# Attention stage of a hybrid layer: how the value product leaves its bank, and in which step it is normalised and projected

## The chip, the cores and the metric

The kernel runs on one core of a Trainium2 chip. The time is the device time of one execution in microseconds. The kernel before was timed three times: median 3178.95 us, from 3177.85 to 3180.24.

## The reference, cut to what matters

A hybrid layer over a sequence of L = 1024 tokens with D = 256 channels, in float32:

```python
x = x + mamba(layernorm(x), ...)
x = x + ffn(layernorm(x), ...)
x = x + attn_b(layernorm(x), Wq, Wk, Wv, Wo)
x = x + ffn(layernorm(x), ...)
```

`ffn` is itself an attention followed by a mixture of 16 experts (each token uses 4), and `attn_b` is an attention alone. So attention is computed three times. Each time it is, with 32 query heads, 8 key and value heads and 64 channels a head:

```python
q, k, v = h @ wq, h @ wk, h @ wv             # (1024, 32*64), (1024, 8*64), (1024, 8*64)
q, k = rope(q, k)                            # four query heads share one k and one v
attn = softmax(where(causal, q @ k.T / 8, -inf))
x = x + (attn @ v).reshape(1024, 2048) @ wo
```

## The kernel before

Stages follow each other behind barriers: the Mamba block, then attention and the expert stage of the first `ffn`, then `attn_b`, then the second `ffn`. The change lies in `attention` (L244 to L642) alone, which is called three times.

**Steps.** The work is cut into 64 steps, one for each pair of a key/value group (8 groups of 4 query heads) and a query tile (8 tiles of 128 rows). `GROUP_TILE` (L232) holds their order: tiles 0 to 3 of group 0, then for every group its tiles 4 to 7 mixed with tiles 0 to 3 of the next one (4, 5, 0, 6, 1, 7, 2, 3), then tiles 4 to 7 of the last group. Tile t looks at t + 1 blocks of 128 keys, so the steps differ in length, and their kinds repeat every eight steps. `spans` writes out the first steps, then runs a hardware loop of three passes over `BODY` = 16 steps, then writes out the rest; `FIRST` is the step at which the loop begins.

**Pipeline.** The order on each engine is the order of the code. In step n an engine handles several (group, tile) pairs at once: scores and exponentials of n, the transposes of the probabilities and most of the value product of n-1, the end of the value product of n-2 and its way out of the bank, the output projection of n-3, the rotation of q and k of n+1 and the projection to q, k, v of n+3. A step has four slots, s = 0 to 3, one for each head of the group:

- TensorE: in every slot the scores of head s (L353, and the causal mask, L355); in slot 0 the transposes of q and k of n+1 (`turn_qk`, L387); in slot 2 the projection of n+3 (`project`, L375); in slot 3 `output`, that is the output projection of n-3 (L403) and the transposes of the rows of reciprocals of n-2. Then, in every slot, transposes of probabilities (`turn`, L421) and the products with v (`values`, L433 with pT_hi and L436 with pT_lo). Two slots share a score bank, so the scores of head 3 wait for the exponential of head 1.
- ScalarE: in slot 0 oT_hi of n-3 (L469) and the copies of q and k out of the shared bank (L476, L479); in slot 1 the copies of the value product of n-2 (L485 to L490); in slot 2 the copy of the projection (L496); in every slot pT_hi (L503), the copy of the transposed probabilities out of their bank, and the exponential (L507). Behind tiles 1 and 5 stand the splits of the next group's weights (L517).
- VectorE: in every slot the maximum (L525); pT_lo (L561), the second part of the split transposed probabilities; the second parts of q and k (L533, L538); in slot 3 the normalisation oT of n-2 (L551) and the sum into the residual of n-3 (L556); in slot 2 the reciprocals of n-1 (L568).
- GpSimd: per step oT_lo of n-3 (L617), the sum of the value product's parts of n-2 (o_packed, L623), the rows of reciprocals of n-2 (rec_rows, L624), then the rotation of n+3 (L599 to L611), and at times the second parts of split weights (L633).
- SyncE: a loop that loads the next group's two weight tiles (L1491) when their buffers are free (L574 to L577).

**Why the product has parts.** Float32 numbers are split into two parts that TensorE takes quickly, and three products of parts make one exact enough product. The value product keeps two of these sums on partitions 0 to 63 and 64 to 127 of one bank (`o_ps`, 128 x 512, four heads of 128 query rows). On the way out they are laid side by side, two heads to 128 partitions, so that o_packed can add main and rest. Each of the four copies moves 64 x 256:

```python
for part in range(2):
    src = o_ps[part * HD:(part + 1) * HD, :].rearrange("p (j x n) -> p j x n", j=PAIRS, x=2)
    for x in range(2):
        ins = a.activation(o_parts[part][x * HD:(x + 1) * HD, :, :], src[:, :, x, :], ACT.Copy)
ins.then_inc(o_evac, 1)
```

The bank is free for the product of n-1 when `o_evac` is signalled (`values` waits for it).

Of the kernel before, what the change touches and what calls it, by code (L numbers as in the profile page):

```python
# [19 lines left out]
ALU = mybir.AluOpType  # L20
# [3 lines left out]
P = 128  # L24
# [211 lines left out]
FIRST = 5  # L236
# [7 lines left out]
def attention(c, h_parts, w, acc):  # L244
# [11 lines left out]
             "at_exp", "at_t", "at_hi", "at_lo", "at_pv", "at_oev", "at_pk", "at_rec", "at_rows", "at_rc", "at_norm",  # L256
             "at_ohi", "at_olo", "at_op", "at_add"]
    (proj_done, raw_done, turned_parts, v_hi_done, rope_done, tq_done, qhi_done, qlo_done, s_done, max_done,
     exp_done, t_done, hi_done, lo_done, pv_done, o_evac, pack_done, rec_done, rows_done, rc_done, norm_done, ohi_done,
# [4 lines left out]
    per_step.update({s: 4 for s in (s_done, max_done, exp_done)})  # L264
    wqkv, wo, rope = w.parts[0], w.parts[1], w.rope
# [3 lines left out]
    with ExitStack() as ctx:  # L269
# [13 lines left out]
        rec = sb("rec", [P, 2, G])  # L283
        rec_rows = sb("rec_rows", [P, G, HD])
        o_parts = [sb(f"o_{part}", [P, PAIRS, P]) for part in ("main", "rest")]
        packed = sb("o_packed", [P, PAIRS, P])
# [33 lines left out]
        def spans(eng, program):  # L320
# [7 lines left out]
            for n in range(FIRST + BODY * loops, STEPS + 3):  # L328
                program(n, None)
# [10 lines left out]
        with nc.Block() as block:  # L340
            @block.tensor
            def _(pe):
# [15 lines left out]
                def shared_free(n, it):  # L358

                    if real(n - 3, it):  # L360
                        pe.wait_ge(norm_done, at(norm_done, n - 3, 1, it))
                    if real(n - 4, it):
                        pe.wait_ge(add_done, at(add_done, n - 4, 1, it))
# [15 lines left out]
                def turn_qk(n, it):  # L379
                    m = n + 1  # L380
                    if real(n - 3, it):
# [8 lines left out]
                def output(n, it):  # L390
# [6 lines left out]
                    m = n - 3  # L397
# [8 lines left out]
                    m = n - 2  # L406
# [32 lines left out]
                def step(n, it):  # L439
                    for s in range(4):  # L440
# [6 lines left out]
                        if s == 3 and (real(n - 3, it) or real(n - 2, it)):  # L447
                            output(n, it)
# [10 lines left out]
            def _(a):  # L459
# [4 lines left out]
                def step(n, it):  # L464
                    for s in range(4):
                        if s == 0 and real(n - 3, it):
                            m = n - 3
# [13 lines left out]
                        if s == 1 and real(n - 2, it):  # L481
                            m = n - 2
                            a.wait_ge(pv_done, at_block(pv_done, last_block(m), it))
                            if real(m - 1, it):
                                a.wait_ge(pack_done, at(pack_done, m - 1, 1, it))  # L485
                            for part in range(2):
                                src = o_ps[part * HD:(part + 1) * HD, :].rearrange("p (j x n) -> p j x n", j=PAIRS, x=2)
                                for x in range(2):
                                    ins = a.activation(o_parts[part][x * HD:(x + 1) * HD, :, :], src[:, :, x, :], ACT.Copy)  # L489
                            ins.then_inc(o_evac, 1)  # L490
# [19 lines left out]
                        if s == 3:  # L510
                            for part, t, freed in ((0, 1, proj_done), (1, 5, op_done)):
# [1149 lines left out]
```

## Time and profile before

| | |
|---|---|
| median of three runs | 3178.95 us |
| the profiled execution | 3183.65 us |
| its span, first to last instruction | 3181.9 us |
| mean granted TensorE clock | 0.929 |
| busy: TensorE / its weight loads | 2769.3 / 2249.7 us |
| busy: VectorE / ScalarE / GpSimd | 2099.8 / 1986.3 / 1373.9 us |
| the three attention stretches | about 412 to 1118, 1439 to 2146, 2165 to 2873 us |

In the profile's names PE is TensorE's matmul, PEld its weight load, DVE VectorE, ACT ScalarE, POOL GpSimd, SP SyncE, and L489 is line 489 of the kernel. Transposes are matmuls with the identity (`ident`). "banks" is the accumulation memory of TensorE. A row in a timeline gives the start and the duration of one instruction or of several equal ones in a row, and in brackets how long its engine had stood idle and what ended that.

### The profile page before, as it was taken

Reading aid. Unit: us, or ns where it says so; the run is one execution under the profiler, and the core shown is the slowest. Engines: PE = TensorE matmul, PEld = TensorE weight load, DVE = VectorE, ACT = ScalarE, POOL = GpSimd, SP = SyncE. Lnnn points to the kernel's source line nnn. Section 1 sums busy time; section 2 is a strip of 40 time slices with the busy share of each in tenths; the row PEclk is TensorE's granted clock in tenths of the full one; section 3 lists DMA queues with packets and bytes.
Section 4 is the critical chain, followed back from the end, with each engine's and each line's share of the span. In section 5 each row is a group of like instructions: output and inputs, shape, how many; then the busy total and the mean of one; then the engine's idle time right before and its main releaser. Section 6 shows DMA issues by size and latency. Waiting matters only on the chain. (4 is left out here: it accounts for less than half of the span.)

```text
span 3181.9 us, 53350 instructions
## 1 busy us (share of the span) xinstructions
PE 2769.3 (87%) x16338; PEld 2249.7 (71%) x16338; DVE 2099.8 (66%) x3886; ACT 1986.3 (62%) x4661; POOL 1373.9 (43%) x2173
## 2 busy tenths in 40 slices
PE   5799879899899879987989989986998989987998
PEld 3466557777777768876777777765777777776887
DVE  5444457777777756665777777765777777775666
ACT  3222158788788733336888878865887888873333
POOL 1456355555555212215555555525555555531221
PEclk9566679999999979997999999997999999997999
DMA  1000000000000011100000000000000000001110
GB/s 48 1 1 0 16 14 9 10 10 9 10 4 1 1 50 50 49 25 17 6 10 10 9 10 4 1 1 29 9 10 10 9 10 5 1 1 50 50 45 28
DMA packets 16234, 50.54 MB, mean 16 GB/s; under 512 B 2016, under 2 KB 4960, under 8 KB 15968
## 3 DMA queue, kind: packets, MB, share of 16 engines
q1 hardware_dynamic: 15968, 47.30, 4.5%
q8 instruction: 129, 2.11, 0.3%
q14 instruction: 137, 1.12, 0.1%
HBM read 46.25 MB, written 1.05 MB: 15 GB/s over the span
## 5 line engine op out<-in xcount | busy, mean ns | idle before, releaser
L561 DVE TENSOR_TENSOR pT_lo<-banks,pT_hi 128x512 fp32r<-128x512 f32 x864 | 575.0, 689 | 377.8 <-ACT pT_hi L503 370.0
L503 ACT ACTIVATE pT_hi<-banks 128x512 fp32r<-128x512 f32 x864 | 493.3, 598 | 268.5 <-PE banks L421 261.2
L525 DVE TENSOR_REDUCE nmax<-banks 128x1 f32<-128x768 f32 (+7 forms) x768 | 576.4, 751 | 124.5 <-PE banks L355 120.3
L421 PE MATMUL banks<-ident,prob 128*128 128x128 f32 x3456 | 517.6, 280 | 110.3 <-DVE pT_lo L561 92.5
L507 ACT ACTIVATE prob<-banks,nmax 128x768 f32<-128x768 f32 (+7 forms) x768 | 570.0, 742 | 68.6 <-DVE nmax L525 68.5
L353 PE MATMUL banks<-kT,qT 128*128 128x512 f32 (+3 forms) x2304 | 572.9, 357 | 45.6 <-ACT prob L507 37.5
L353 PEld LDWEIGHTS banks<-kT,qT 128*128 128x128 f32 x2304 | 412.7, 191 | 145.1 <-ACT prob L507 59.0
L421 PEld LDWEIGHTS banks<-ident,prob 128*128 128x128 f32 x3456 | 381.5, 141 | 183.3 <-DVE pT_lo L561 148.2
L433 PE MATMUL banks<-pT_hi,v 128*128 128x512 f32 x864 | 381.8, 442 | 0.0
L623 POOL TENSOR_TENSOR o_packed<-o_main,o_rest 128x256 f32<-128x256 f32 x192 | 141.2, 735 | 541.2 <-ACT o_rest L489 541.2
L436 PE MATMUL banks<-pT_lo,v 128*128 128x512 f32 x864 | 345.5, 400 | 5.1 <-DVE pT_lo L561 5.0
L913 POOL TENSOR_TENSOR w_lo<-w_raw,w_hi 128x1536 fp32r<-128x1536 f32 x30 | 105.2, 3505 | 406.3 <-ACT w_hi L843 406.3
L599 POOL TENSOR_TENSOR rope_a<-qkv_raw,rope 128x320 f32<-128x320 f32 x192 | 168.2, 876 | 185.6 <-ACT qkv_raw L496 185.6
L617 POOL TENSOR_TENSOR oT_lo<-oT,oT_hi 128x256 fp32r<-128x256 f32 x192 | 140.1, 730 | 233.9 <-ACT oT_hi L469 233.9
L818 PE MATMUL banks<-h_hi,w_hi 128*128 128x512 f32 x512 | 202.2, 395 | 13.9 <-PEq L668 13.9
L533 DVE SCALAR_TENSOR_TENSOR qT<-banks,qT 64x256 fp32r<-64x256 f32 x384 | 162.2, 422 | 68.3 <-ACT kT L479 61.4
L857 ACT ACTIVATE hid_hi<-hid 128x512 fp32r<-128x512 f32 x128 | 80.9, 632 | 197.1 <-DVE hid L878 197.1
L375 PE MATMUL banks<-wqkv_hi,h_hi 128*128 128x384 f32 x384 | 152.9, 398 | 58.0 <-DVE kT L538 32.7
L818 PE MATMUL banks<-h_lo,w_hi 128*128 128x512 f32 x512 | 201.7, 394 | 0.0
L818 PE MATMUL banks<-h_hi,w_lo 128*128 128x512 f32 x512 | 200.8, 392 | 0.0
L436 PEld LDWEIGHTS banks<-pT_lo,v 128*128 128x128 f32 x864 | 165.2, 191 | 33.0 <-DVE pT_lo L561 15.2
L355 PE MATMUL banks<-causal,ident 128*128 128x128 bf16 x768 | 178.4, 232 | 0.0
(194 smaller groups left out, 6079.7 us busy)
## 6 DMA issues: line engine op xcount, KB each, us to landing
w_raw<-in_experts SPq DMA_DIRECT2D x32, 768.0 KB, 4.2
wqkv_raw<-in_ffn_wqkv SPq DMA_DIRECT2D x16, 384.0 KB, 3.0
wo_raw<-in_ffn_wo SPq DMA_DIRECT2D x16, 256.0 KB, 2.7
wqkv_raw<-in_attn_wqkv SPq DMA_DIRECT2D x8, 384.0 KB, 3.0
wo_raw<-in_attn_wo SPq DMA_DIRECT2D x8, 256.0 KB, 2.6
mb_w_in<-in_w_in SPq DMA_DIRECT2D x1, 1344.0 KB, 7.8
x_res<-in_x SPq DMA_DIRECT2D x1, 1024.0 KB, 5.5
rope<-in_ffn_rope SPq DMA_DIRECT2D x2, 512.0 KB, 4.5
```

The lines of the kernel that those rows point to most:

```text
L353: pe.matmul(s_ps[:, lo:hi], qT[n % 2][:, h // 2, h % 2, :], kT[par][:, part, lo:hi], start=part == 0, stop=part == 1 and hi < width)
L355: pe.matmul(s_ps[:, width - P:width], c.ident16[:, :], c.causal16[:, :], start=False, stop=True).then_inc(s_done, 1)
L421: ins = pe.transpose(pt[b % 2][:, h * P:(h + 1) * P], prob[m % 2][:, h, j * P:(j + 1) * P], c.ident[:, :])
L433: pe.matmul(o_ps, V[:, j, 1:3, :].rearrange("p a d -> p (a d)"), pT_hi[:, b % RING, :], start=j == 0, stop=False)
L436: pe.matmul(o_ps, V[:, j, 0:2, :].rearrange("p a d -> p (a d)"), pT_lo[:, b % RING, :], start=False, stop=j == last).then_inc(pv_done, 1)
L503: a.activation(pT_hi[:, b % RING, :], pt[b % 2], ACT.Copy).then_inc(hi_done, 1)
L507: a.activation(prob[n % 2][:, s, 0:width], s_of(s)[:, 0:width], ACT.Exp, bias=nmax[:, s:s + 1], scale=1.0, accum_out=sums[:, n % 2, s:s + ...
L525: v.tensor_reduce(nmax[:, h:h + 1], s_of(h)[:, 0:(tile(n) + 1) * P], AX.X, ALU.max, negate=True).then_inc(max_done, 1)
L533: v.scalar_tensor_tensor(out=qT[m % 2][other, :, x, :], in0=shared[half, 0:2 * P].rearrange("p (j n) -> p j n", j=PAIRS), scalar=float(HD) ...
L561: v.tensor_tensor(pT_lo[:, b % RING, :], pt[b % 2], pT_hi[:, b % RING, :].bitcast(F32), ALU.subtract).then_inc(lo_done, 1)
L599: g.tensor_tensor(ra[:, :, :], src, ax(rope[:, 0, t, :], 5), ALU.mult)
L818: ins = pe.matmul(banks[:, 2 * (unit % 2) + mat, :], W[wp][:, mat, k, m * P:(m + 1) * P], H[hp][:, k, s * 512:(s + 1) * 512], start=n == 0 ...
```

## The change

The four copies of the value product become one copy of the whole bank, 128 x 512, into a new buffer `o_all`. SyncE waits for it and issues four DMA transfers from `o_all` to `o_main` and `o_rest`, 64 partitions by 2 x 128 numbers each (64 KB), which lay the heads side by side; each adds 16 to a new semaphore `crossed`. GpSimd's sum waits for all four (64), and stands at the end of its step, behind the rotation. ScalarE's copy of step n-2 waits for the crossing of n-3 in place of the sum of n-3. The normalisation, its transposes of reciprocals and their rows move from n-2 to n-3, the output projection, its split and its sum into the residual from n-3 to n-4. The loop starts one step later, and one more step is written out at the end. Reciprocals have four buffers instead of two, the parts and their sum two instead of one. The split of the next group's output weights moves from behind tile 5 to behind tile 6, since it waits for an output projection that comes a step later. SyncE's loop over weights becomes part of its steps, behind the transfers of the step.

```diff
-FIRST = 5
+FIRST = 6
...
+    per_step[crossed] = 64
...
-        rec = sb("rec", [P, 2, G])
+        rec = sb("rec", [P, 4, G])
         rec_rows = sb("rec_rows", [P, G, HD])
-        o_parts = [sb(f"o_{part}", [P, PAIRS, P]) for part in ("main", "rest")]
-        packed = sb("o_packed", [P, PAIRS, P])
+        o_all = sb("o_all", [P, PAIRS, 2, P])
+        o_parts = [[sb(f"o_{part}{i}", [P, PAIRS, P]) for part in ("main", "rest")] for i in range(2)]
+        packed = [sb(f"o_packed{i}", [P, PAIRS, P]) for i in range(2)]
...
-            for n in range(FIRST + BODY * loops, STEPS + 3):
+            for n in range(FIRST + BODY * loops, STEPS + 4):
...
                 def shared_free(n, it):
-                    if real(n - 3, it):
-                        pe.wait_ge(norm_done, at(norm_done, n - 3, 1, it))
                     if real(n - 4, it):
-                        pe.wait_ge(add_done, at(add_done, n - 4, 1, it))
+                        pe.wait_ge(norm_done, at(norm_done, n - 4, 1, it))
+                    if real(n - 5, it):
+                        pe.wait_ge(add_done, at(add_done, n - 5, 1, it))
...
                def output(n, it):
...
-                    m = n - 3
+                    m = n - 4
...
-                    m = n - 2
+                    m = n - 3
...
-                        if s == 0 and real(n - 3, it):
-                            m = n - 3
+                        if s == 0 and real(n - 4, it):
+                            m = n - 4
...
                             m = n - 2
                             a.wait_ge(pv_done, at_block(pv_done, last_block(m), it))
                             if real(m - 1, it):
-                                a.wait_ge(pack_done, at(pack_done, m - 1, 1, it))
-                            for part in range(2):
-                                src = o_ps[part * HD:(part + 1) * HD, :].rearrange("p (j x n) -> p j x n", j=PAIRS, x=2)
-                                for x in range(2):
-                                    ins = a.activation(o_parts[part][x * HD:(x + 1) * HD, :, :], src[:, :, x, :], ACT.Copy)
-                            ins.then_inc(o_evac, 1)
+                                a.wait_ge(crossed, at(crossed, m - 1, 64, it))
+                            a.activation(o_all[:, :, :, :].rearrange("p j x n -> p (j x n)"), o_ps, ACT.Copy).then_inc(o_evac, 1)
...
-                            for part, t, freed in ((0, 1, proj_done), (1, 5, op_done)):
+                            for part, t, freed in ((0, 1, proj_done), (1, 6, op_done)):
...
-                        if s == 3 and real(n - 2, it):
-                            m = n - 2
+                        if s == 3 and real(n - 3, it):
+                            m = n - 3
...
-                            v.tensor_tensor(oT[:, :], rec_ps, packed[:, :, :].rearrange("p j n -> p (j n)"),
+                            v.tensor_tensor(oT[:, :], rec_ps, packed[m % 2][:, :, :].rearrange("p j n -> p (j n)"),
                                             ALU.mult).then_inc(norm_done, 1)
-                        if s == 3 and real(n - 3, it):
-                            m = n - 3
+                        if s == 3 and real(n - 4, it):
+                            m = n - 4
...
-                            v.reciprocal(rec[:, m % 2, :], sums[:, m % 2, :]).then_inc(rec_done, 1)
+                            v.reciprocal(rec[:, m % 4, :], sums[:, m % 2, :]).then_inc(rec_done, 1)
...
-                with sp.Fori(0, HKV - 1, 1) as it:
-                    for part in range(2):
-                        sp.wait_ge(w.lo_done[part], count(w.lo_done[part], 1, (it, 1)))
-                        w.load(sp, part, bass.ds(it * P + P, P))
+                def step(n, it):
+                    if real(n - 2, it):
+                        m = n - 2
+                        sp.wait_ge(o_evac, at(o_evac, m, 1, it))
+                        for part in range(2):
+                            for x in range(2):
+                                sp.dma_start(o_parts[m % 2][part][x * HD:(x + 1) * HD, :, :],
+                                             o_all[part * HD:(part + 1) * HD, :, x, :]).then_inc(crossed, 16)
+                    for part, ahead in ((0, 10), (1, 7)):
+                        grp = (n + ahead) // 8
+                        if (n + ahead) % 8 == 0 and 1 <= grp < HKV:
+                            sp.wait_ge(w.lo_done[part], w.at(w.lo_done[part], grp - 1, 1, it))
+                            w.load(sp, part, slice(grp * P, (grp + 1) * P) if it is None
+                                   else bass.ds(it * (2 * P) + grp * P, P))
+                spans(sp, step)
...
                 def step(n, it):
                     if real(n - 3, it):
-                        m = n - 3
+                        g.wait_ge(rec_done, at(rec_done, n - 3, 1, it))
+                    if real(n - 4, it):
+                        m = n - 4
                         g.wait_ge(ohi_done, at(ohi_done, m, 1, it))
                         g.tensor_tensor(oT_parts[1][:, :], oT[:, :], oT_parts[0][:, :].bitcast(F32),
                                         ALU.subtract).then_inc(olo_done, 1)
+                    if real(n - 3, it):
+                        g.tensor_copy(rec_rows[:, :, :], bx(rec[:, (n - 3) % 4, :], HD)).then_inc(rows_done, 1)
+                    if real(n + 3, it):
+                        rotate(n + 3, it)
                     if real(n - 2, it):
                         m = n - 2
-                        g.wait_ge(rec_done, at(rec_done, m, 1, it))
-                        g.wait_ge(o_evac, at(o_evac, m, 1, it))
-                        g.tensor_tensor(packed[:, :, :], o_parts[0][:, :, :], o_parts[1][:, :, :], ALU.add).then_inc(pack_done, 1)
-                        g.tensor_copy(rec_rows[:, :, :], bx(rec[:, m % 2, :], HD)).then_inc(rows_done, 1)
-                    if real(n + 3, it):
-                        rotate(n + 3, it)
-                    for part, t in ((0, 1), (1, 5)):
+                        g.wait_ge(crossed, at(crossed, m, 64, it))
+                        g.tensor_tensor(packed[m % 2][:, :, :], o_parts[m % 2][0][:, :, :], o_parts[m % 2][1][:, :, :],
+                                        ALU.add).then_inc(pack_done, 1)
+                    for part, t in ((0, 1), (1, 6)):
                         grp = split_group(n, t, it)
                         if grp is not None:
 
```

On ScalarE this is the middle of a step of tile 6 in the loop, slots 0 and 1 (at_pv is the end of a block of the value product, at_pk GpSimd's sum, at_cross the landing of the transfers, at_t a transpose of probabilities, at_max a maximum, at_tq the transposes of q and k, at_norm the normalisation). Before:

```order
L469 ACTIVATE oT_hi<-oT 128x256 [waits at_norm]
L476 ACTIVATE qT<-banks 64x2x128 [waits at_tq]
L476 ACTIVATE qT<-banks 64x2x128
L479 ACTIVATE kT<-banks 128x128
L506 REGISTER_ALU
L507 ACTIVATE prob,sums<-banks,nmax 128x896 [waits at_max]
L489 ACTIVATE o_main<-banks 64x256 [waits at_pk,at_pv]
L489 ACTIVATE o_main<-banks 64x256
L489 ACTIVATE o_rest<-banks 64x256 x2
L500 REGISTER_ALU
L503 ACTIVATE pT_hi<-banks 128x512 [waits at_pv,at_t]
```

and now:

```order
L505 ACTIVATE prob,sums<-banks,nmax 128x896 [waits at_max]
L487 REGISTER_ALU [waits at_pv]
L488 ACTIVATE o_all<-banks 128x512 [waits at_cross]
L498 REGISTER_ALU
L500 REGISTER_ALU [waits at_t]
L501 ACTIVATE pT_hi<-banks 128x512 [waits at_pv]
```

Between the first exponential of the step and pT_hi one instruction stands where four stood, and it waits for the transfers of the step before instead of GpSimd's sum of the step before.

On GpSimd this is one step in the loop (at_oev is the last copy of the value product, at_rec the reciprocals, at_ohi oT_hi, at_ev the copy of the projection). Before:

```order
L617 TENSOR_TENSOR oT_lo<-oT,oT_hi 128x256 [waits at_ohi]
L623 TENSOR_TENSOR o_packed<-o_main,o_rest 128x256 [waits at_oev,at_rec]
L624 COPY rec_rows<-rec 128x256
L592 REGISTER_ALU
L599 TENSOR_TENSOR rope_a<-qkv_raw,rope 128x320 [waits at_tq,at_ev]
L600 TENSOR_TENSOR rope_b<-qkv_raw,rope 128x5x32
L601 TENSOR_TENSOR rope_b<-qkv_raw,rope 128x5x32
L603 CAST v<-qkv_raw 128x64
L605 TENSOR_TENSOR qk<-rope_a,rope_b 128x256 [waits at_rab]
L608 TENSOR_TENSOR qk<-rope_a,rope_b 128x128
L611 TENSOR_TENSOR v<-qkv_raw,v 128x64 [waits at_vhi]
```

and now:

```order
L628 TENSOR_TENSOR oT_lo<-oT,oT_hi 128x256 [waits at_ohi,at_rec]
L631 COPY rec_rows<-rec 128x256
L601 REGISTER_ALU
L608 TENSOR_TENSOR rope_a<-qkv_raw,rope 128x320 [waits at_tq,at_ev]
L609 TENSOR_TENSOR rope_b<-qkv_raw,rope 128x5x32
L610 TENSOR_TENSOR rope_b<-qkv_raw,rope 128x5x32
L612 CAST v<-qkv_raw 128x64
L614 TENSOR_TENSOR qk<-rope_a,rope_b 128x256 [waits at_rab]
L617 TENSOR_TENSOR qk<-rope_a,rope_b 128x128
L620 TENSOR_TENSOR v<-qkv_raw,v 128x64 [waits at_vhi]
L636 REGISTER_ALU
L637 TENSOR_TENSOR o_packed<-o_main,o_rest 128x256 [waits at_cross]
```

The sum stood ahead of the rotation and waited for ScalarE; now it stands last and waits for the transfers.

On GpSimd, at the end of an attention, behind the last rotations, before:

```order
L623 TENSOR_TENSOR o_packed<-o_main,o_rest 128x256 [waits at_oev,at_rec]
L624 COPY rec_rows<-rec 128x256
L617 TENSOR_TENSOR oT_lo<-oT,oT_hi 128x256 [waits at_ohi]
L340 UNCONDITIONAL_BRANCH
```

and now:

```order
L637 TENSOR_TENSOR o_packed<-o_main,o_rest 128x256 [waits at_cross]
L628 TENSOR_TENSOR oT_lo<-oT,oT_hi 128x256 [waits at_ohi,at_rec]
L631 COPY rec_rows<-rec 128x256
L628 TENSOR_TENSOR oT_lo<-oT,oT_hi 128x256 [waits at_ohi]
L342 UNCONDITIONAL_BRANCH
```

Behind the last sum stood one copy and one oT_lo, that of the last step; now there stand the oT_lo of the step before the last, the copy and the oT_lo of the last step.

## Rows read from the trace of the kernel before

**Rows 1.** Busy us by stretch: PE, PEld, DVE, ACT, POOL, PEclk, DMA share, GB/s.

```profile
1439.00:2146.00 707.00, 626.10 (x3840) 512.90 (x3840) 493.53 (x927) 554.06 (x1392) 358.61 (x658) 0.98 0.03 8
```

**Rows 2.** Groups by line, whole span: busy us, mean ns | idle before, releaser.

```profile
L489 ACT ACTIVATE o_rest<-banks 64x256 f32<-64x256 f32 x384 | 145.7, 379 | 4.4
L489 ACT ACTIVATE o_main<-banks 64x256 f32<-64x256 f32 x384 | 143.4, 373 | 6.4 <-PE banks L436 4.2
...
L623 POOL TENSOR_TENSOR o_packed<-o_main,o_rest 128x256 f32<-128x256 f32 x192 | 141.2, 735 | 541.2 <-ACT o_rest L489 541.2
...
L624 POOL COPY rec_rows<-rec 128x256 f32<-128x256 f32 x192 | 76.5, 398 | 0.0
...
L203 ACT ACTIVATE mb_hT<-banks 128x512 f32<-128x512 f32 x4 | 2.4, 597 | 9.4 <-PE banks L218 9.4
```

**Rows 3.** Timeline of a tile 6 step: start us, duration us, instruction [idle before].

```profile
1775.14 1.08 DVE L525 TENSOR_REDUCE nmax<-banks 128x1 f32<-128x896 f32 x1
...
1776.47 0.60 ACT L503 ACTIVATE pT_hi<-banks 128x512 fp32r<-128x512 f32 x1
...
1776.96 1.00 ACT L507 ACTIVATE prob<-banks,nmax 128x896 f32<-128x896 f32 x1
...
1777.10 0.69 DVE L561 TENSOR_TENSOR pT_lo<-banks,pT_hi 128x512 fp32r<-128x512 f32 x1 [0.88 <-ACT pT_hi L503]
...
1777.84 0.50 PE L436 MATMUL banks<-pT_lo,v 128*128 128x512 f32 x1 [0.22 <-DVE pT_lo L561]
...
1778.18 1.00 PE L353 MATMUL banks<-kT,qT 128*128 128x512 f32 x4
```

**Rows 4.** Timeline of a tile 7 step.

```profile
1800.10 0.23 PE L355 MATMUL banks<-causal,ident 128*128 128x128 bf16 x1
...
1800.60 1.20 DVE L525 TENSOR_REDUCE nmax<-banks 128x1 f32<-128x1024 f32 x1
...
1802.04 0.41 DVE L556 TENSOR_TENSOR x_res<-x_res,banks 128x256 f32<-128x256 f32 x1
...
1802.55 0.52 PE L387 MATMUL banks<-ident,qk 128*128 128x128 f32 x3 [0.35 <-issue]
```

**Rows 5.** Timeline, steps of tiles 5 (weight split), 1 and 3.

```profile
1761.60 0.63 ACT L517 ACTIVATE wo_hi<-wo_raw 128x512 fp32r<-128x512 f32 x1
...
1786.26 1.29 DVE L561 TENSOR_TENSOR pT_lo<-banks,pT_hi 128x512 fp32r<-128x512 f32 x2 [0.16 <-ACT pT_hi L503]
...
1819.45 0.41 PE L375 MATMUL banks<-wqkv_hi,h_hi 128*128 128x384 f32 x1 [0.54 <-DVE kT L538]
```

**Rows 6.** Timeline, end of the middle attention stretch.

```profile
2132.28 1.25 PE L421 MATMUL banks<-ident,prob 128*128 128x128 f32 x8 [1.68 <-DVE pT_lo L561]
...
2139.30 0.77 ACT L489 ACTIVATE o_main<-banks 64x256 f32<-64x256 f32 x2 [1.12 <-PE banks L436]
...
2144.40 0.55 PE L403 MATMUL banks<-wo_hi,oT_hi 128*128 128x256 f32 x1 [1.86 <-POOL oT_lo L617]
...
2146.06 0.42 DVE L556 TENSOR_TENSOR x_res<-x_res,banks 128x256 f32<-128x256 f32 x1 [2.72 <-PE banks L403]
```

**Rows 7.** SyncE's issues in the timeline; then issues: KB each, median us to landing.

```profile
391.85 0.43 SPq L1491 DMA_DIRECT2D wqkv_raw<-in_ffn_wqkv  x1
392.32 0.42 SPq L1491 DMA_DIRECT2D wo_raw<-in_ffn_wo  x1
...
wqkv_raw<-in_attn_wqkv SPq DMA_DIRECT2D x8, 384.0 KB, 3.0
...
wo_raw<-in_attn_wo SPq DMA_DIRECT2D x8, 256.0 KB, 2.6
...
mb_w_out<-in_w_out SPq DMA_DIRECT2D x1, 512.0 KB, 8.9
```

**Rows 8.** Timeline: GpSimd behind the rotation (tile 6 step), first use on TensorE.

```profile
1781.89 0.73 POOL L617 TENSOR_TENSOR oT_lo<-oT,oT_hi 128x256 fp32r<-128x256 f32 x1
...
1789.60 0.36 PE L403 MATMUL banks<-wo_hi,oT_hi 128*128 128x256 f32 x1
```

More of the change, by code:

```diff
@@ L255, in attention @@
     names = ["at_proj", "at_ev", "at_rab", "at_vhi", "at_rope", "at_tq", "at_qhi", "at_qlo", "at_s", "at_max",
-             "at_exp", "at_t", "at_hi", "at_lo", "at_pv", "at_oev", "at_pk", "at_rec", "at_rows", "at_rc", "at_norm",
+             "at_exp", "at_t", "at_hi", "at_lo", "at_pv", "at_oev", "at_cross", "at_pk", "at_rec", "at_rows", "at_rc", "at_norm",
              "at_ohi", "at_olo", "at_op", "at_add"]
     (proj_done, raw_done, turned_parts, v_hi_done, rope_done, tq_done, qhi_done, qlo_done, s_done, max_done,
-     exp_done, t_done, hi_done, lo_done, pv_done, o_evac, pack_done, rec_done, rows_done, rc_done, norm_done, ohi_done,
+     exp_done, t_done, hi_done, lo_done, pv_done, o_evac, crossed, pack_done, rec_done, rows_done, rc_done, norm_done, ohi_done,
      olo_done, op_done, add_done) = (c.sem(x) for x in names)
@@ L380, in turn_qk @@
                     m = n + 1
-                    if real(n - 3, it):
+                    if real(n - 4, it):
                         shared_free(n, it)
@@ L446, in step @@
                             project(n, it)
-                        if s == 3 and (real(n - 3, it) or real(n - 2, it)):
+                        if s == 3 and (real(n - 4, it) or real(n - 3, it)):
                             output(n, it)
@@ L614, in step @@
                     if real(n - 3, it):
-                        m = n - 3
+                        g.wait_ge(rec_done, at(rec_done, n - 3, 1, it))
+                    if real(n - 4, it):
+                        m = n - 4
                         g.wait_ge(ohi_done, at(ohi_done, m, 1, it))
```

## The prediction, made before the changed kernel was run

> **What bounds the kernel now.** I read in this order: the busy times of the three attention stretches, the groups by line, the timelines of one group of eight steps engine by engine, and the timeline of a stretch's end. The change touches the attention function alone. It runs three times, and each of its stretches lasts some 707 us and holds 64 steps, so a step lasts 11.0 us on average. In such a stretch TensorE is busy 626 us, ScalarE 554, VectorE 494 and GpSimd 359 [rows 1]: nobody is full, the four engines hand work round. A saving on one of them therefore counts only at the places where another one stands still for it. The groups show what is shortened: the value product leaves its bank in four ScalarE copies of 373 and 379 ns [rows 2], 1.50 us in every step, in slot 1, ahead of the next copy of transposed probabilities (pT_hi, L503) and of the step's second exponential (L507). GpSimd's 541 us of idle time before the sum o_packed [rows 2] looks like the great prize and is none: GpSimd has half the stretch free, and a step later nothing stands still for this sum.
>
> **What is removed: three ScalarE instructions a step.** One copy of 128x512 from a bank takes 597 ns where the trace has it [rows 2], so 1.50 - 0.60 = 0.90 us are saved a step, 0.90 x 192 = 173 us of ScalarE time. How much of it reaches the end depends on the kind of step, and the kinds repeat every eight steps (query tiles 4, 5, 0, 6, 1, 7, 2, 3). I went through one group in the middle stretch.
>
> Tile 6 gains most [rows 3]. pT_hi starts at 1776.47, right behind the copies, and the exponential at 1776.96. With the copies over 0.9 earlier, at about 1775.6, the exponential waits for its maximum instead, which ends at 1775.14 + 1.08 = 1776.22: 0.7 us earlier. VectorE, idle for 0.88 before pT_lo, starts that at 1776.22 too. On TensorE the product L436 stands 0.22 idle for pT_lo, and the scores of head 3 at 1778.18 wait for that exponential. At least the 0.22 goes, at most 0.7; TensorE's own work ahead of L436 does not move, so that not all of the 0.7 can be had, and I take 0.5, between the two.
>
> Tile 7 [rows 4]: the scores of head 3 end at 1800.10 + 0.23 = 1800.33, yet VectorE takes their maximum only at 1800.60, because its earlier work slipped behind the late pT_hi. From there the way is straight: normalisation and sum of the output (ends 1802.45), then TensorE's transposes at 1802.55, which wait for that sum. Gain: 0 to 0.4; I take 0.3, nearer to the 0.27 seen.
>
> The other six gain little. In tile 1 VectorE waits 0.16 for pT_hi and behind that TensorE has other work; in tile 3 the projection waits 0.54 for VectorE's kT [rows 5], which no copy of the product holds up. For tiles 0, 1, 2 and 5 together I count 0.25 (0 to 0.6), for 3 and 4 nothing. Sum of a group: 0.5 + 0.3 + 0.25 = 1.05, with ends 0.2 and 1.7; eight groups of steps make 8.4 (1.6 to 13.6) a stretch. In the first step behind the last scores TensorE stands 1.68 for pT_lo [rows 6] behind the same copies, and there all 0.9 count: **9.3 us a stretch**, with ends 2.5 and 14.5.
>
> **What is added: the crossing, and where it lies.** SyncE waits for the copy and issues four transfers of 64 KB. Two issues stand 0.47 apart [rows 7] without waiting for a landing, so the fourth goes out 1.4 us after the first. Of the sizes that the trace has, 384 KB land in 3.0 and 256 KB in 2.6 us [rows 7]; carried on along that line 64 KB need 2.0. The crossing is then 1.4 + 2.0 = 3.4 us (2.4 to 10.3, the upper end with the 8.9 us of a load that stood behind others).
>
> Within the stretch I cost it at nothing. GpSimd's sum, which waits for it, now stands behind the rotation, and the rotation, begun by ScalarE's copy of the projection, ends at 1781.9 where o_lo follows it [rows 8]: 6.3 us after the new copy's end at 1775.6. The sum's 0.74 us push o_lo from 1781.89 to about 1782.6, but TensorE uses that o_lo only at 1789.60 [rows 8]. Queued behind the sum on GpSimd are o_lo, the rows of reciprocals and the next rotation; the cover of some 7 us is gone only if a crossing takes over 12. ScalarE's own wait for the last crossing is a whole step old, and SyncE's weight loads go behind the four transfers two steps or more before their use.
>
> The first split of the output weights (0.63 us on ScalarE [rows 5]) moves from the end of tile 5's step to the end of tile 6's. Before both following steps ScalarE goes straight on to q's copies, so one loses what the other gains: nothing.
>
> At the end of a stretch the crossing stands bare. Now the last copies start at 2139.30, the last product at 2144.40 and the last sum ends at 2146.06 + 0.42 = 2146.48 [rows 6]. With the change: 0.9 less for the copies; 3.4 for the crossing; 0.73 more, since GpSimd in its order does o_lo of the step before (0.73 in [rows 8]) behind the last sum; and TensorE's output of that step, 2146.06 - 2144.40 = 1.66 at the pace seen there, then stands between, of which 0.40 runs beside the rows of reciprocals (398 ns in [rows 2]). -0.9 + 3.4 + 0.73 + 1.26 = **4.5 us a stretch** (3.5 to 11.4).
>
> The Trainium skill, "DMA: Bandwidth & Descriptors", section "Anatomy of one DMA", speaks against four small transfers: each bears a fixed part of about 2.0 us beside its bytes over 436 GB/s, stated there for transfers that GpSimd issues. An estimate by that page is 2.15 us for 64 KB; one after the other the four would take 8.6 us and the end would lose 9.7 instead of 4.5, for a time of about 3180 us. The trace's issues, which go out without waiting for a landing, agree with paying the fixed part once.
>
> **The sum.** Three stretches: 3 x (4.5 - 9.3) = -14 us. The profiled execution took 3183.65 us (span 3181.9), 4.7 above the median of the runs, 3178.95; against it the sum gives 3169.5, against the median 3165. I predict **3165 us**.
>
> **Rivals.** *The saving goes through whole.* If pT_hi and the second exponential gate every step of tiles 5, 6 and 7 to the full 0.90, that is some 25 steps a stretch, 22.5 - 4.5 = 18 us, 54 in all: about 3125 us. For it: in those steps ScalarE passes from one of these instructions to the next without idle time. Against it: the maximum that ends at 1776.22, and VectorE's own queue in tile 5.
>
> *The end outweighs the body* (slower). If VectorE's order (maximum, q, k, then pT_lo) takes over in all kinds of step, as in tile 3, only the 0.9 of the first step behind the scores is left, and the end costs 4.5: 3 x 3.6 = +11, about 3190 us; with a crossing of 8.6 us some 3205. It decides from a body gain below 3.6 a stretch, which is under half of what I read, or from a crossing of 8 us on.
>
> *The move leaves no trace.* A gain of half my size, or a crossing of some 8 us, and 3179 us stays within the 0.2% (6 us) that a measurement of this kernel can tell.
>
> *GpSimd becomes a link.* Only from a crossing of 12 us on would the rotation be held up; each microsecond beyond would cost up to 192 us. No transfer in the trace takes that long. I give it almost nothing.
>
> **Chances.** My forecast (3145 to 3172) 0.51, the whole saving 0.13, no difference 0.18, slower 0.18 (0.02 of it GpSimd). So faster by over 0.2% 0.64, within 0.2% 0.18, slower 0.18. The range that should hold it 8 times in 10 leaves out the whole saving and the far slower end: 3142 to 3192 us; the forecast's own range is 3145 to 3172.
>
> **What would show it.** Right: one 128x512 copy of about 0.6 us in place of four; crossings near 3.4 us from the first issue to the last landing; GpSimd's sum behind the rotation without idle time of note; steps of tiles 6 and 7 shorter by 0.3 to 0.5 and those of tiles 3 and 4 unchanged; the time from the last copy to the last sum about 12 us instead of 7.2. Wrong: idle time before the sum on GpSimd, TensorE's waits for kT as long as the saving, or instructions of the same shape that take longer beside the new transfers.

## The result

The changed kernel takes 3146.43 us in the median of four runs (3137.74 to 3147.76), the kernel before beside it 3179.59: a ratio of 0.9889, with an interval from 0.987 to 0.9908, or 33 us less. The forecast was 14 us less, to 3165. The direction was as forecast and the time lies in the range, 1.4 us above the lower end of 3145, but the gain was more than twice the one worked out. Timed again beside other runs of the kernel before, the changed kernel gave 0.9923 (0.9894 to 0.9952), some 25 us less. The traces of the two timings, against the one trace of the kernel before, show 32 and 34 us less in the part that was changed.

### The profile page after: what moved, and what is told of

Same layout as the page of the kernel before. It is cut to its first block and busy times, and to the rows that moved or that the text cites. A ratio compares the mean times of both kernels' runs of the same rounds, so it can differ in the third digit from the quotient of the medians.

```text
span 3146.0 us, 53815 instructions
## 1 busy us (share of the span) xinstructions
PE 2745.5 (87%) x16338; PEld 2254.5 (72%) x16338; DVE 2085.4 (66%) x3886; ACT 1831.9 (58%) x4085; POOL 1370.3 (44%) x2173
## 3 DMA queue, kind: packets, MB, share of 16 engines
HBM read 46.25 MB, written 1.05 MB: 15 GB/s over the span
## 5 line engine op out<-in xcount | busy, mean ns | idle before, releaser
L501 ACT ACTIVATE pT_hi<-banks 128x512 fp32r<-128x512 f32 x864 | 501.3, 601 | 266.7 <-PE banks L423 263.2
L830 PE MATMUL banks<-h_hi,w_hi 128*128 128x512 f32 x512 | 201.9, 394 | 13.9 <-PEq L680 13.9
```

The lines of the kernel that those rows point to most:

```text
L501: a.activation(pT_hi[:, b % RING, :], pt[b % 2], ACT.Copy).then_inc(hi_done, 1)
L830: ins = pe.matmul(banks[:, 2 * (unit % 2) + mat, :], W[wp][:, mat, k, m * P:(m + 1) * P], H[hp][:, k, s * 512:(s + 1) * 512], start=n == 0 ...
```

## The profile after

The profiled execution took 3147.76 us. The page's busy times, then the middle stretch (columns as in [rows 1]), then the groups that answer to [rows 2] and the four transfers' landing times, which answer to [rows 7]:

```profile
span 3146.0 us, 53815 instructions
PE 2745.5 (87%) x16338; PEld 2254.5 (72%) x16338; DVE 2085.4 (66%) x3886; ACT 1831.9 (58%) x4085; POOL 1370.3 (44%) x2173
```

```profile
1431.00:2123.00 692.00, 616.64 (x3828) 513.22 (x3828) 488.59 (x928) 500.08 (x1196) 348.92 (x647) 0.98 0.14 31
```

```profile
L488 ACT ACTIVATE o_all<-banks 128x512 f32<-128x512 f32 x192 | 116.6, 607 | 4.2 <-PE banks L438 4.2
...
L637 POOL TENSOR_TENSOR o_packed<-o_main,o_rest 128x256 f32<-128x256 f32 x192 | 141.7, 738 | 83.0 <-DMA o_rest<-o_all 83.0
```

```profile
o_main<-o_all SPq DMA_DIRECT2D x384, 64.0 KB, 2.0
o_rest<-o_all SPq DMA_DIRECT2D x384, 64.0 KB, 2.0
```

ScalarE does what was forecast: one copy of 607 ns, 117 us in place of the 289 of [rows 2], 172 less (173 forecast). GpSimd's sum waits 83 us for landings, but only in 15 of its 192 times, the last five of each stretch, where no rotation is left ahead of it; in all other steps the transfers have landed when it comes. In a step of tile 6 of the middle stretch (start, duration, instruction, idle before; it answers to [rows 3]):

```profile
1752.74 0.60 ACT L488 ACTIVATE o_all<-banks 128x512 f32<-128x512 f32 x1
...
1752.97 1.08 DVE L523 TENSOR_REDUCE nmax<-banks 128x1 f32<-128x896 f32 x1
...
1753.22 0.61 ACT L501 ACTIVATE pT_hi<-banks 128x512 fp32r<-128x512 f32 x1
...
1754.09 1.01 ACT L505 ACTIVATE prob<-banks,nmax 128x896 f32<-128x896 f32 x1 [0.26 <-DVE nmax L523]
...
1755.22 0.39 PE L438 MATMUL banks<-pT_lo,v 128*128 128x512 f32 x1
```

As forecast, the exponential now waits for the maximum (0.26) and TensorE's product no longer waits for pT_lo.

The three stretches can be taken apart by the starts of TensorE's transposes of q and k, one place in every step. The table has the mean of the three stretches in us: the first five steps (-1 to 3), the ordinary steps 4 to 60, the three steps around each of the loop's two returns (20 to 22, 36 to 38), step 61, and the end, from the last transposes to the end of the last sum; the end holds the last two steps (tiles 6 and 7) too. The last column is a group of eight ordinary steps, the sum of the medians of the eight kinds; the same kind agrees to some 0.05 us from kernel to kernel where nothing was done to it. The other columns come from one trace each and hold single steps that last some 1.5 us longer, so that a microsecond in them says little. Six kernels of the experiments are in it.

| kernel | first | ordinary | returns | 61 | end | stretch | group of 8 |
|---|---|---|---|---|---|---|---|
| before | 36.6 | 536.3 | 70.3 | 11.7 | 44.8 | 699.6 | 84.41 |
| after | 35.4 | 527.4 | 67.6 | 10.9 | 47.6 | 688.9 | 82.81 |
| copy_alone | 36.0 | 525.9 | 68.5 | 10.9 | 41.1 | 682.5 | 82.83 |
| copy_loop_later | 35.9 | 527.0 | 67.8 | 10.9 | 41.6 | 683.2 | 82.82 |
| loop_later | 36.6 | 536.1 | 66.6 | 11.2 | 45.0 | 695.6 | 84.40 |
| depth_alone | 35.6 | 539.2 | 67.4 | 11.2 | 45.6 | 699.0 | 84.47 |
| no_loop | 36.7 | 536.7 | 64.9 | 11.2 | 45.4 | 694.9 | 84.50 |
| tail_split5_no_loop | 35.4 | 527.0 | 64.8 | 10.9 | 43.3 | 681.5 | 82.87 |

The changed kernel is 10.7 us a stretch shorter, 32 in all; the rest of the 36 us between the two spans lies outside the attention.

## The experiments

**The copy alone.**

```diff
-                            for part in range(2):
...
-                                    ins = a.activation(o_parts[part][x * HD:(x + 1) * HD, :, :], src[:, :, x, :], ACT.Copy)
+                            a.activation(o_all[:, :, :, :].rearrange("p j x n -> p (j x n)"), o_ps, ACT.Copy).then_inc(o_evac, 1)
...
-                        g.tensor_tensor(packed[:, :, :], o_parts[0][:, :, :], o_parts[1][:, :, :], ALU.add).then_inc(pack_done, 1)
+                        g.tensor_tensor(packed[:, :, :], o_all[:, :, 0, :], o_all[:, :, 1, :], ALU.add).then_inc(pack_done, 1)
```

> The kernel before with one edit: the four 64x256 copies of the value product become one 128x512 copy. No transfers; the old depth, GpSimd's old order, the old place of the weight split and of the loop. So that the sum keeps its size without a crossing, it adds two heads of the same part instead of the two parts of a head: the placing of the heads is left out. Theory 1 (the 0.90 us that ScalarE saves a step is the whole cause of the gain): a group of eight steps gets 1.6 us shorter as in the changed kernel, the first group about 1.2, and the end of a stretch 0.9 shorter instead of 2.8 longer: some 13 us a stretch, about 3140 us. Theory 2 (the deeper pipeline or the new order on GpSimd brings most): at most the 4 to 5 us a stretch, about 3165 us or more.

Measured: ratio 0.9838 (0.98 to 0.9876), 17.1 us a stretch, 51 in all. A group of eight steps has the length of the changed kernel's, 82.83 us: the copies are the whole gain of the ordinary steps. They give more than either theory said, and the end gains 3.7. Where it lies inside a group, tiles 4, 5, 0, 6, 1, 7, 2, 3: 0, 0.25, 0.10, 0.58, 0.08, 0.33, 0.23, 0. How the step of tile 5 gets its 0.25, first before, then with the copy alone:

```profile
1754.60 1.08 ACT L503 ACTIVATE pT_hi<-banks 128x512 fp32r<-128x512 f32 x2
...
1755.23 1.29 DVE L561 TENSOR_TENSOR pT_lo<-banks,pT_hi 128x512 fp32r<-128x512 f32 x2 [0.17 <-ACT pT_hi L503]
...
1755.98 0.66 PE L421 MATMUL banks<-ident,prob 128*128 128x128 f32 x4 [0.39 <-DVE pT_lo L561]
```

```profile
1710.12 1.10 ACT L499 ACTIVATE pT_hi<-banks 128x512 fp32r<-128x512 f32 x2
...
1711.58 1.28 DVE L557 TENSOR_TENSOR pT_lo<-banks,pT_hi 128x512 fp32r<-128x512 f32 x2
...
1712.32 0.66 PE L421 MATMUL banks<-ident,prob 128*128 128x128 f32 x4
```

VectorE waited 0.17 for pT_hi, and TensorE's transposes 0.39 behind that: both waits are gone. Tile 2 has the same chain (VectorE 0.14 idle for pT_hi, too short for the brackets of the view).

**The depth and GpSimd's order without the copy.**

```diff
-                            a.activation(o_all[:, :, :, :].rearrange("p j x n -> p (j x n)"), o_ps, ACT.Copy).then_inc(o_evac, 1)
+                            for part in range(2):
...
+                                    ins = a.activation(o_parts[m % 2][part][x * HD:(x + 1) * HD, :, :], src[:, :, x, :], ACT.Copy)
...
-                                sp.dma_start(o_parts[m % 2][part][x * HD:(x + 1) * HD, :, :],
```

> The changed kernel with the four 64x256 copies of ScalarE straight into the parts again and no transfers; normalisation and projection one step deeper, GpSimd's sum last in its step, the split behind tile 6, the loop a step later, all as in the changed kernel. Theory 1 (ScalarE's copies are the cause): the groups of eight steps stay as long as before (10.55 us for the step of tile 5, 8.70 for tile 6), the end of a stretch gets some 2.0 us longer; 3179 + 6, less what the place of the loop brings (3 to 9 us): 3176 to 3185 us. Theory 2 (the depth brings most): about 3155 us or less.

Measured: 1.0031 (1.0009 to 1.0054). The group stays at 84.47 us and the stretch at 699.0. Depth and order bring nothing themselves. As the change is built, they make room for the crossing; but the order is not needed for that, as the next run shows, and whether the depth is, no run shows, since none has the crossing at the old depth.

**GpSimd's sum ahead of the rotation again** (the two blocks of the step change places).

> The changed kernel with GpSimd's sum ahead of the rotation again, as it stood before, and everything else as in the changed kernel. Theory 1 (the sum's new place is what hides the crossing): the rotation now waits for the landing, some 4 us behind the copy's end; where the copy of the projection comes earlier than that (in the kernel before the sum ended 1 to 3 us ahead of it), the rotation starts 1 to 3 us later in the short steps, its q and k come just in time, and the loss is 0 to 1 us a step, 0 to 60 us in all. Rival (there is room enough): the steps keep their lengths to 0.05 us.

Measured, in a single execution: stretches of 689.1 us against 688.9, a group of 82.85. The rival is right, though the sum now waits 900 us for landings instead of 83, 4.7 in each of its 192 times:

```profile
L635 POOL TENSOR_TENSOR o_packed<-o_main,o_rest 128x256 f32<-128x256 f32 x192 | 140.9, 734 | 900.4 <-DMA o_rest<-o_all 900.4
```

The sum's place, on which the forecast let the hiding rest, was not needed.

**The transfers twice.**

```diff
+                                sp.dma_start(o_more[m % 2][part][x * HD:(x + 1) * HD, :, :],
+                                             o_all[part * HD:(part + 1) * HD, :, x, :]).then_inc(crossed, 16)
```

> The changed kernel with each of the four transfers issued twice, the second time into buffers that nobody reads, and the sum waiting for all eight. Theory 1 (inside the stretch the crossing is hidden, at the end it stands bare): the steps keep their lengths (8.12 us for tile 6, 12.52 for tile 2), the crossing grows by four issues of 0.64 us, 2.6 us, and so does the end of each stretch, from 47.6 to about 50.2 us; 8 us in all. Rival (the crossing or its traffic already weighs on the steps): steps of several kinds get longer by 0.1 us or more, 20 us or more in all.

Measured, in a single execution: a group of 82.83 us, the end 50.2 us, 2.6 longer, as theory 1 had it. The stretch is 693.4 us, 4.4 longer and not 2.6: five single steps of tile 1 last 1.5 us more, against one in the changed kernel. The kernel before with the late split, which has no crossing at all, shows five such steps too (below), so they come without transfers; whether more transfers make them more frequent, one execution can't tell. By the group, the crossing is free inside the stretch, and at the end it costs its whole length.

**The loop a step later, alone, and a step earlier in the changed kernel** (`FIRST` 6 and 5; with 5 the changed kernel adds some projections to another tile's rows, since the order of tiles repeats only from step 2 on).

> The kernel before with the hardware loop beginning at step 6 instead of 5, nothing else. Theory 1 (the two returns of the loop in a stretch cost less when they fall behind the step of tile 5 than behind that of tile 4): in the trace of before they cost 2.7 and 3.3 us a stretch, in that of after 2.4 and 2.6 with two clock dips in them and 1.4 without: 1 to 3 us a stretch, 3170 to 3176 us. Rival (the place costs nothing, the difference comes from the shorter copies): 3179 us.

> The changed kernel with the hardware loop beginning at step 5 as before, nothing else. Theory 1 (the place of the loop's return is part of the gain): 3 to 9 us more than the changed kernel, 3149 to 3155 us. Rival (the place costs nothing): 3146 us.

Measured: 0.9971 (0.9945 to 0.9997) and 0.9938 (0.9912 to 0.9963). In the traces the later loop gives 4.0 us a stretch alone, 3.6 of it at the returns; the earlier one takes 3.7, of which 2.0 stand at the returns and 1.8 in the ordinary steps, where four of tile 1 last 1.5 us more. TensorE and ScalarE at a return, before (ahead of a step of tile 5) and with the loop later (ahead of tile 0):

```profile
1664.79 0.95 PE L353 MATMUL banks<-kT,qT 128*128 128x512 f32 x4 [1.68 <-ACT prob L507]
...
1665.65 0.42 ACT L469 ACTIVATE oT_hi<-oT 128x256 fp32r<-128x256 f32 x1 [1.60 <-issue]
```

```profile
1673.21 0.43 PE L353 MATMUL banks<-kT,qT 128*128 128x128 f32 x2 [1.39 <-ACT prob L507]
...
1674.48 0.42 ACT L469 ACTIVATE oT_hi<-oT 128x256 fp32r<-128x256 f32 x1 [1.10 <-issue]
```

**No loop at all** (`spans` writes out every step).

> The kernel before with all steps of the attention written out, no hardware loop, nothing else. Theory 1 (the returns of the loop cost what the longer steps around them show, 2.7 and 3.3 us a stretch): the steps 20, 21, 36 and 37 fall to 9.93 and 10.56 us like their kind elsewhere, 6 us a stretch, 18 us in all: about 3161 us against 3179. Rival (the longer code costs as much elsewhere, or the gaps come from something else at these places): no gain, 3179 us or more.

Measured: 0.9963 (0.9937 to 0.9989); steps 20, 21, 36 and 37 fall to 9.94 and 10.56 us, 14 us in all in the traces, where 18 were expected.

**The split's place.** Behind tile 5 in the changed kernel, behind tile 6 in the kernel before (`(1, 5, op_done)` and `(1, 6, op_done)`).

> The changed kernel with the split of the output weights behind tile 5 again, nothing else. Theory 1 (the split only shifts time between two steps): the step of tile 0 goes from 11.11 back to about 11.62 us, that of tile 1 from 12.27 back to about 11.75, as in the run with the copy alone; a group of eight steps stays within 0.05 us, 3146 us but for single clock dips in the step of tile 1 (1.5 us each), which then have no reason to be there: 3141 to 3146 us. Rival (the split's new place is part of the gain): a group gets 0.2 us or more longer, 3151 us or more.

> The kernel before with the split of the output weights behind tile 6, nothing else. Theory 1 (the deeper pipeline brings the single clock dips): the step of tile 0 gets 0.5 us shorter and that of tile 1 0.5 us longer, and no step of tile 1 shows the 1.5 us more (13.3 to 13.9 us) that single ones show in the kernels with the deeper pipeline. Rival (the longer wait of TensorE in the step of tile 1 brings the dips): one or more of the 21 steps of tile 1 show it here too.

Measured: 0.9891 (0.9848 to 0.9934) and stretches of 689.3 us; the kernel before with the late split, in a single execution, 700.9 us against 699.6. The step of tile 0 takes 0.5 more and that of tile 1 0.5 less, or the other way round; the group stays at 82.83 and 84.40. By the group, the split moves time and gains none, as forecast. But single steps of tile 1 that last 1.5 us more show up in the kernel before with the late split, five of them: the rival is right, it doesn't take the deeper pipeline to bring them. The changed kernel with the split behind tile 5 has none in tile 1, as expected, but two in tile 0.

**The copy with the later loop.**

> The kernel with the copy alone (the sum adds two heads of one part, so that the placing of the heads is left out), with the loop beginning at step 6. Theory 1 (the copy and the place of the loop add up, and the lower clock behind the returns comes with the deeper pipeline): the three stretches together fall from 2047.6 by about 12 us to 2035, steps 22 and 38 stay near 11 us in all three stretches. Rival (the shorter copies at this place of the loop bring the lower clock): steps 22 and 38 show 13 to 14 us in one stretch or more, as in the changed kernel, and the sum is 2041 us or more.

Measured, in a single execution: 683.2 us a stretch, not 678. The rival's signs are there: steps 22 and 38 took 10.6 to 13.9 us in the six places, and the loop's gain is not found on top of the copy's. Against this kernel the changed one is 5.7 us a stretch longer, and 6.0 of that is the end.

**A version that beats both.** The last step's product goes straight into the parts by four copies, its normalisation comes ahead of the projection of the step before, and the split stands behind tile 5 (tail_split5); then with the loop at step 8, and with all steps written out.

```diff
+                            if it is None and m == STEPS - 1:
+                                a.wait_ge(pack_done, at(pack_done, m - 2, 1, it))
...
-        oT_parts = [sb(f"oT_{part}", [P, PAIRS * P], F32R) for part in ("hi", "lo")]
+        oT_parts = [[sb(f"oT_{part}{i}", [P, PAIRS * P], F32R) for part in ("hi", "lo")] for i in range(2)]
...
+                    both = [project_out, rows_out]
+                    for part in both[::-1] if it is None and n - 3 == STEPS - 1 else both:
+                        part()
```

> The changed kernel with the split behind tile 5, and another end of a stretch: the last step's product goes straight into the parts by four copies without a crossing, its reciprocals are turned and its normalisation is made ahead of the output projection of the step before (for which oT_hi and oT_lo get two buffers). Theory 1 (the end loses what it was seen to lose, by the crossing and by the step that stands between): from 2110.88 on the copies take 1.5, the sum 0.75, oT_lo 0.75, the normalisation 0.5, two projections 3.3 and the sums, so that the last sum ends some 7.8 instead of 12.1 us behind the copies; the end of each stretch falls from 47.6 to about 43.3 us, 13 us in all, 3128 to 3134 us. Rival (the end is set by something else): it stays above 46 us.

> As the kernel with the new end and the split behind tile 5, but the loop begins at step 8, so that it returns ahead of a step of tile 1 (the loads of the first weights move by two steps to allow it). Theory 1 (what a return costs depends on the kind of step behind it): the two steps around a return stand at another height above their kind than the 2.4 and 2.6 us at step 6 (less where small tiles follow). Rival: the same 2 to 3 us each.

> The changed kernel with the split behind tile 5, the new end of a stretch, and all steps written out. Theory 1 (the changed kernel still pays for the returns and for the lower clock behind them): in its traces steps 21, 22, 37 and 38 stand 4 to 8 us a stretch above their kind, so 12 to 25 us less than with the loop (3133): 3108 to 3121 us. Rival (as above): 3133 us or more.

Measured: 0.9843 (0.9811 to 0.9876), the end 43.4 us; the loop at step 8, in a single execution, no better (687.1 us a stretch against 685.7); written out **0.9816 (0.9783 to 0.9848), 3116.1 us** in the median. The changed kernel stood beside other runs of the kernel before, at 0.9889 and 0.9923; in the traces the written-out one is 22 us faster. Of the 12 to 25 us forecast for writing out the steps, the traces show 13.

**The changed kernel again.**

> The changed kernel once more, beside the others. Each stretch should last 687 to 692 us, the steps as in its first trace to 0.05 us; the ratio to before 0.987 to 0.991. Where its runs scatter, the theory is that the loop's returns sometimes fall into a lower granted clock, some 3 us each, and that the stage ahead of the first attention varies by itself.

Measured: 0.9923 (0.9894 to 0.9952), a smaller gain than expected; its stretches, 686.2, 692.2 and 686.1, repeat within 2 us those of the first trace (686.8, 692.2, 687.8). The stage ahead of the first attention took 424.5 us in this trace and 415.9 in the first.

## Why the forecast was too small

**The copies were the step that failed.** The working had 8.4 us a stretch for the steps and 0.9 for each of the last two copies, 10.2 in all; copy_alone shows 17.1, which is above the working's upper end too (14.5, and 0.9 for the last copies). The way from a copy to the end of a step was right, its size was not. The two kinds that were followed to the end were right: tile 6 gave 0.58 (0.5 forecast), tile 7 0.33 (0.3). The term that was mis-sized is the one for tiles 0, 1, 2 and 5, passed over with 0.25 together: they gave 0.66, above the upper end of 0.6. The row for tile 1 in [rows 5], VectorE idle 0.16 for pT_hi, was read as harmless, and in tile 1 it nearly is (0.08); tile 5 has the same idle time, and there TensorE's transposes wait 0.39 behind it. So a group came to 1.58 instead of 1.05, which is 4.2 of the 6.9 us that were missing.

The rest lies outside the groups, in the steps around the loop's returns (1.7), step 61 (0.8), the first steps (0.6) and the end (3.7), which the working took for steps like others or left out. Not all of it is certain to be the copies' doing. Of the 0.8 of step 61, 0.5 comes from one step of the kernel before that took 12.80 us, against 11.18 in the other two stretches. For the end the working had 1.8, and 0.8 more for the two steps that lie in it. Of the 1.1 beyond that, 0.7 in two stretches out of three is the last output projection: its six products ran at the lower clock in the kernel before and at the full one with the copy alone. The second of the six, first before, then with the copy alone:

```profile
2144.75 0.41 PE L403 MATMUL banks<-wo_lo,oT_hi 128*128 128x256 f32 x1
```

```profile
2090.75 0.28 PE L403 MATMUL banks<-wo_lo,oT_hi 128*128 128x256 f32 x1
```

The granted clock was 0.59 from 2143 to 2147 us before, and 1.00 from 2088.5 to 2092 us with the copy alone. Why it differs was not tested.

**The cost side was right.** From the last copy (2110.88) to the end of the last sum (2122.62 + 0.42) 12.16 us passed, forecast about 12:

```profile
2110.88 0.60 ACT L488 ACTIVATE o_all<-banks 128x512 f32<-128x512 f32 x1 [1.12 <-PE banks L438]
...
2111.50 1.24 SPq L578 DMA_DIRECT2D o_main<-o_all  x2
...
2112.78 1.26 SPq L578 DMA_DIRECT2D o_rest<-o_all  x2
...
2115.51 0.72 POOL L637 TENSOR_TENSOR o_packed<-o_main,o_rest 128x256 f32<-128x256 f32 x1 [4.54 <-DMA o_rest<-o_all]
2116.19 0.72 POOL L628 TENSOR_TENSOR oT_lo<-oT,oT_hi 128x256 fp32r<-128x256 f32 x1
...
2117.06 0.55 PE L405 MATMUL banks<-wo_hi,oT_hi 128*128 128x256 f32 x1 [5.11 <-POOL oT_lo L628]
...
2122.62 0.42 DVE L554 TENSOR_TENSOR x_res<-x_res,banks 128x256 f32<-128x256 f32 x1 [2.73 <-PE banks L405]
```

The crossing, from the end of the copy (2111.48) to the start of the sum, took 4.03 us instead of 3.4: four issues fill 2.54 us where 0.47 apart was assumed, and a transfer lands in 2.0 us as extrapolated. The step before stands between, as the working said. In the sum the end cost 6.0 without the copies' gain (the changed kernel's 47.6 against the 41.6 of copy_loop_later), 5.4 forecast. The 4.03 us for four transfers of 2.0 us each show that they overlap. The Trainium skill, "DMA: Bandwidth & Descriptors", section "Anatomy of one DMA", gives a transfer that GpSimd issues a fixed part of about 2.0 us. The 2.0 us measured for 64 KB are near it, though SyncE issues these; no run here has one that GpSimd issues.

**What was costed at nothing.** Inside the stretch the crossing (cross_twice) and the split (split_at_5) cost nothing in a group, as said; the sum's new place on GpSimd was not even needed (sum_first). The later loop was not costed at all. Alone it is worth some 4 us a stretch (loop_later), on top of the copies nothing in the one execution traced (copy_loop_later).

**The sum, per stretch:** copies -17.1; the later loop on top of them +0.7; depth, crossing and end +5.7; together -10.7, which makes 32 us in three stretches. Of the rivals, the whole saving was nearest in kind, but not by its mechanism: no step took the full 0.90.

**What stays open.** Behind a return, step 22 or 38 can take some 3 us more at a lower granted clock, in the changed kernel in the middle stretch, in both its traces. Away from the returns, single steps take 1.5 us more: in the 16 traces there are 29 such steps among steps 4 to 60, and in every one the clock falls from 1.00 to 0.50 for some microseconds. One in the kernel before with the late split, TensorE's longest wait in it and the 4 us behind that wait:

```profile
673.88 1.25 PE L421 MATMUL banks<-ident,prob 128*128 128x128 f32 x8 [1.58 <-DVE pT_lo L561]
```

```profile
675.00:679.00 4.00, 3.77 (x16) 3.43 (x15) 2.56 (x6) 2.64 (x8) 1.51 (x3) 0.59 0.02 6
```

Which kind of step is hit goes with the split's place. All 19 in the seven traces of kernels that split behind tile 6 are of tile 1, all 10 in the nine that split behind tile 5 are of tile 0, with the deep pipeline or without, with the loop or written out. The split moves TensorE's longest wait of the group, the one for pT_lo, from tile 0 (1.18 us, and 1.06 in tile 1) to tile 1 (1.58 us, and 0.66 in tile 0). So the late split, which costs nothing in a group, is perhaps not quite free; single traces don't settle it. The same wait is mostly followed by a step of the usual length; what makes the clock fall in one execution of a step and not in the next was not found.

## What to carry to other kernels

Where four engines hand work round and none is full, follow a shortened instruction through every kind of step to the engine that waits last, the short waits too: a wait of 0.17 us on VectorE stood for 0.25 us of a step of tile 5. A transfer that is added behind a step of slack is free in the steady part and costs its full length at each end of the pipeline, so let the last step go the old way. Look at where a hardware loop returns before taking its place for neutral.

## What the runs showed that was not expected

A return of the hardware loop costs some 2.7 and 3.2 us of step length in the kernel before (no_loop against it), more than any part of the change inside a group of eight steps. It can be followed by a lower clock, though a lower clock also comes without a return. The middle stretch of the changed kernel around its first return (columns as in [rows 1], PEclk third from the end):

```profile
1655.00:1659.00 4.00, 1.44 (x14) 1.20 (x12) 1.62 (x4) 2.47 (x7) 0.85 (x2) 1.00 0.02 4
1659.00:1663.00 4.00, 3.71 (x16) 3.43 (x15) 2.09 (x6) 1.72 (x5) 0.45 (x1) 0.57 0.50 96
1663.00:1667.00 4.00, 4.00 (x28) 3.62 (x28) 2.26 (x6) 1.85 (x6) 3.65 (x8) 1.00 0.17 68
```

TensorE was busy for 1.44 of 4 us, then ran at 0.57 of full speed, most of the slice at 1.2 instead of 2.4 GHz; step 22 took 13.7 us there and 11.0 and 11.2 in the other two stretches.

The stage ahead of the first attention, which no kernel here changes, lasted between 399.7 and 424.5 us in the profiled executions; all that is neither this stage nor one of the three stretches took 662 to 665 us in every one. The medians of the kernel before went from 3167.9 to 3182.4 us, most likely for the same reason, though it was traced only once. The ordinary steps of the attention repeat to 0.05 us; a few microseconds of change are read there and not in the medians.
